# A transformer layer on one core: preparation of weights, tables and class token reorganised inside one program

**Profile.** How to read it: one execution, slowest core, us unless ns; L and a number is a source line. 1 busy time by engine, 2 the same in 40 slices (tenths; PEclk the granted TensorE clock), 3 DMA queues, 4 the chain that set the end, 5 groups by cost and what they waited for, 6 DMA issues and landing times.

```text
span 549.7 us, 11921 instructions
## 1 busy us (share of the span) xinstructions
PE 494.8 (90%) x4664; PEld 455.4 (83%) x4664; DVE 429.7 (78%) x520; ACT 203.4 (37%) x261; POOL 251.0 (46%) x172
## 2 busy tenths in 40 slices
PE   0805997959999999999999999999999999999976
PEld 0302556859999999999999999999999999999965
DVE  5999899977878786867787777778787878786771
ACT  1111444534251625334343525352525244343410
POOL 5838663675171726353443627170716253541301
PEclk9965898979999999999999999999999999999978
DMA  7924200210103031212121220203030212121211
GB/s 295 400 108 154 95 1 10 49 39 11 33 27 78 14 74 35 63 38 48 38 48 38 48 56 30 57 29 76 10 76 21 67 46 48 38 39 39 39 39 39
DMA packets 51670, 34.29 MB, mean 62 GB/s; under 512 B 37536, under 2 KB 46240, under 8 KB 51392
## 3 DMA queue, kind: packets, MB, share of 16 engines
q1 hardware_dynamic: 51648, 33.99, 22.4%
HBM read 21.00 MB, written 12.98 MB: 62 GB/s over the span
## 4 chain that ended last, share of the span: by engine, by line
PE 76%; DVE 6%; ACT 1%; issue 0%; DVEq 0%
PE F L805 35%; PE Q L805 24%; PE T L863 5%; PE T L823 5%; PE HT L832 3%; DVE fl L1061 2%; PE F L875 2%; PE F L886 1%; PE T L888 1%; DVE E L1052 1%; DVE ot L1024 1%; DVE qk L994 1%; DVE ET L1014 0%; DVE mx L1007 0%; DVE E L1008 0%
## 5 line engine op out<-in xcount | busy, mean ns | idle before, releaser
L805 PE MATMUL F<-fh,hh 128*128 128x256 f32 x544 | 112.1, 288 | 1.1 <-ACT hh L763 1.1
L805 PE MATMUL F<-fl,hh 128*128 128x256 f32 x544 | 108.9, 282 | 0.0
L662 POOL TENSOR_TENSOR QA<-qkc,cst 128x1024 f32<-128x1024 f32 x17 | 41.7, 2455 | 128.9 <-DMA qkc<-qk_scratch 128.9
L805 PE MATMUL Q<-wh,hh 128*128 128x256 f32 x408 | 94.3, 298 | 0.0
L805 PE MATMUL Q<-wl,hh 128*128 128x256 f32 x408 | 87.8, 282 | 0.0
L805 PEld LDWEIGHTS F<-fh,hh 128*128 128x128 f32 x544 | 84.4, 192 | 3.4 <-ACT hh L763 1.5
L805 PEld LDWEIGHTS F<-fl,hh 128*128 128x128 f32 x544 | 84.4, 192 | 0.0
L805 PE MATMUL F<-fh,hl 128*128 128x256 f32 x544 | 71.4, 284 | 0.0
L763 ACT ACTIVATE hh<-hw 128x512 fp32r<-128x512 f32 x34 | 21.5, 633 | 132.6 <-DVE hw L1033 131.1
L805 PEld LDWEIGHTS Q<-wh,hh 128*128 128x128 f32 x408 | 67.9, 191 | 1.6 <-DVE wl L1067 0.3
L805 PEld LDWEIGHTS Q<-wl,hh 128*128 128x128 f32 x408 | 68.1, 191 | 0.5
(11 more groups left out here) (142 smaller groups left out, 846.8 us busy)
## 6 DMA issues: line engine op xcount, KB each, us to landing
out_rows<-E SPq DMA_DIRECT2D x64, 128.0 KB
qk_scratch<-qk SPq DMA_DIRECT2D x17, 256.0 KB, 3.2
qkc<-qk_scratch SPq DMA_DIRECT2D x17, 256.0 KB, 2.7
stage<-in_wt SPq DMA_DIRECT2D x2, 2048.0 KB, 13.8
ring<-in_wq SPq DMA_DIRECT2D x8, 512.0 KB, 8.3
wsum<-in_wkv SPq DMA_DIRECT2D x1, 2048.0 KB, 21.2
xc<-in_x SPq DMA_DIRECT2D x32, 64.0 KB, 2.4
lora_a<-in_fa SPq DMA_DIRECT2D x1, 1024.0 KB, 5.0
```

What stands on the lines that cost most here:

```text
L662: g.tensor_tensor(QA[:, :, :, :], qkc[:, 0, :, :].unsqueeze(2).to_broadcast([P, B, R, D]), mask_q.unsqueeze(1).unsqueeze(3).to_broadcast([ ...
L805: m = mm(dst[:, at:at + 256], t[:, k, :], a[:, k, cols.start + at:cols.start + at + 256], start=(n == 0 and at == 0), stop=(n == 3 * K - 1 ...
```

**Timings so far.**

| what | value |
|---|---|
| time, median of 3 | 550.01 us |
| the profiled execution, its time | 551.5 us |
| its span in the trace | 549.7 us |
| TensorE busy | 494.8 us (90%), 4,664 matmuls |
| VectorE busy | 429.7 us (78%) |
| ScalarE busy | 203.4 us (37%) |
| GpSimd busy | 251.0 us (46%) |
| granted TensorE clock, mean | 0.957 |

**Reference program.**

```python
def tok(A_abslog, A_phase, C, L):                    # C is the input x
    A = jnp.exp(A_abslog + 1j * A_phase); dtA = jnp.log(A)
    Cc = (C[..., 0] + 1j * C[..., 1]) * (A - 1.0) / dtA
    K = jnp.exp(dtA[:, :, None] * jnp.arange(L))
    return 2.0 * jnp.einsum('chn,hnl->chl', Cc, K).real
...
h = tok(A_abslog, A_phase, x, 1024)                  # 32 x 64 x 1024, 64 heads
h = concatenate([broadcast(cls_tok), h], axis=1)     # 32 x 65 x 1024
h = h + attention(layernorm(h), Wq, bq, Wk, bk, Wv, bv)   # softmax over the 32 entries of a head, per token
h = h + (layernorm(h) @ W.T + bias + sum_e coeffs[e] * scales[e] * (layernorm(h) @ A[e].T) @ Bf[e].T)
```

**Patch.** The separate preparation block is gone; each engine begins its program with its part of the preparation and goes on to the groups. Weights are copied into PSUM as 14 units of 128 x 1024 (eight of output weights, four of keys and values, two of queries); TensorE adds the experts and subtracts the mean row there with one matmul of a two-row stationary, ScalarE reads the high part out, and VectorE the low part. Tables are made for heads 0 to 31 first, and for 16 and 16 more by GpSimd and ScalarE in steps 2 to 5. The class token is no group of 128 columns any more: one column is broadcast as the stationary, its projection comes first, and its output product moves into the last step. Groups 1 and 2 are projected in the start, and step 1 is empty. Loads are reordered, and step pairs from 7 on are the loop, from 3 on before.

```diff
-        with ExitStack() as early:          # first block: tables for all heads, sums, merge, centre
-            with nc.Block() as block:
...
-                    def merge(k):
-                        dve.wait_ge(lora_done, k + 1)
-                        v.tensor_tensor(stage[:, k, :], stage[:, k, :], banks[k % LORA_BANKS][:, :], ALU.add).then_inc(merged, 1)
...
+UNITS = [("w", 0), ("w", 1), ("w", 2), ("w", 3), ("w", 4), ("w", 5), ("kv", 0), ("kv", 1), ("w", 6), ("kv", 2),
+         ("kv", 3), ("q", 0), ("q", 1), ("w", 7)]
+BANKS = [0, 1, 2, 0, 1, 2, 0, 1, 3, 2, 0, 1, 2, 3]
...
+                def seed(n):                                   # ScalarE
...
+                    if held_by(n) is not None:
+                        act.wait_ge(unit_lo, held_by(n) + 1)
...
+                    a_.activation(bank, src, ACT.Copy).then_inc(seeded, 1)
+                def high(n):
+                    act.wait_ge(unit_done, n + 1)
+                    a_.activation(hi, bank, ACT.Copy).then_inc(unit_hi, 1)
...
+                def expert(n):                                 # TensorE
+                    _, k = UNITS[n]
+                    pe.wait_ge(seeded, n + 1)
+                    for o in range(2):
+                        for q in range(2):
+                            mm(banks[BANKS[n]][:, 512 * o:512 * o + 512], lora_a[:, q, P * k:P * k + P],
+                               lora_b[:, q, 512 * o:512 * o + 512], start=False, stop=False, skip_group_check=True)
+                def less_mean(n):
+                    pe.wait_ge(mean_lo, 1 if kind == "w" else 2)
...
+                        m = mm(banks[BANKS[n]][:, 512 * o:512 * o + 512], neg[:, :], mrow[:, at:at + 512],
+                               start=False, stop=True, skip_group_check=True)
+                    m.then_inc(unit_done, 1)
...
+                def low(n):                                    # VectorE
+                    dve.wait_ge(unit_hi, n + 1)
+                    v.tensor_tensor(lo, bank, hi.bitcast(F32), ALU.subtract).then_inc(unit_lo, 1)
+                def sum_wt(i):
...
+                    v.tensor_reduce(ksum[:, i, :], stage[:, 4 * i:4 * i + 4, :].rearrange("p k n -> p n k"), AX_X, ALU.add).then_inc(ksum_ready, 1)
...
+                def late_first(r):                             # GpSimd, nine operations on 16 heads
...
                 def start():                                   # TensorE
-                    h_by_token(0, 0)
-                    pe.wait_ge(s["queries_split"], 1)
-                    queries_keys_hi(0, 0)
-                    queries_keys_lo(0, 0)
-                    values_first(0, 0)
-                    values_second(0)
+                    setup()
+                    pe.wait_ge(unit_lo, PROJECTED)
+                    cls_by_token()
+                    cls_projected()
                     h_transposed(1, scored=False)
+                    whole(13)
                     h_by_token(1, 1)
                     queries_keys_hi(1, 1)
                     scores(0)
                     queries_keys_lo(1, 1)
                     values_first(1, 1)
+                    values_second(1)
+                    h_transposed(2, scored=True)
+                    h_by_token(2, 0)
+                    pe.wait_ge(unit_lo, PROJECTED + 1)
                     attention(0)
                     attention_turned(0)
-                    values_second(1)
-                    pe.wait_ge(s["output_split"], K - F_LO_POOL)
-                    pe.wait_ge(s["output_split_pool"], 1)
+                    queries_keys_hi(2, 0)
+                    pe.wait_ge(s["otok_read"], 1)
+                    scores(1)
+                    queries_keys_lo(2, 0)
+                    values_first(2, 0)
+                    attention(1)
+                    attention_turned(1)
+                    values_second(0)
...
                 def step(i, u):
...
+                    if attend and not load:                    # the last step
+                        pe.wait_ge(s["cls_ready"], 1)
+                        pe.wait_ge(s["qk_evac"], i + 1)
+                        pe.wait_ge(s["vt_ready"], i + 1)
+                        run(cls_output(0)).then_inc(s["cls_product"], 1)
                     if attend:
                         attention(i)
...
+                    if attend and not load:
+                        run(cls_output(1)[:CLS_SPLIT])
                     if attend:
                         attention_turned(i)
...
+                    if attend and not load:
+                        run(cls_output(1)[CLS_SPLIT:]).then_inc(s["cls_product"], 1)
```

More of the change, by code:

```diff
@@ L48, with held_by @@
 Z_B, Z_A, Z_V, Z_ALL = 0, 16, 24, 32
-HALVES = 2
 RING = 4
[L51 to L62, removed]
+HEAD = 32
+LATE = 16
+ROUNDS = (H - HEAD) // LATE
+UNITS = [("w", 0), ("w", 1), ("w", 2), ("w", 3), ("w", 4), ("w", 5), ("kv", 0), ("kv", 1), ("w", 6), ("kv", 2),
+         ("kv", 3), ("q", 0), ("q", 1), ("w", 7)]
+BANKS = [0, 1, 2, 0, 1, 2, 0, 1, 3, 2, 0, 1, 2, 3]
+OPEN = 3
+PROJECTED = 13
+def held_by(n):
+    before = [m for m in range(n) if BANKS[m] == BANKS[n]]
+    return before[-1] if before else None
+F1_FIRST, F1_SECOND, V_FIRST, CLS_SPLIT = 2, 16, 14, 12
 C_ID, C_PERM, C_MV, C_MQ, C_MK, C_POW = 0, 128, 256, 260, 264, 268
@@ L190, in tower @@
[L190 to L197, removed]
@@ L512, in tower @@
-        htok = [sb(f"htok{i}", [P, K, P]) for i in range(2)]
+            small, z = sb("small", [P, 8, H], F32, early), sb("z", [P, 2, H], F32, early)
+            kv_sum, q_sum = sb("kv_sum", [P, 2 * G * D], F32, early), sb("q_sum", [P, G * D], F32, early)
+            vv = sb("vv", [P, 2, HEAD, 8], F32, early)
+            sb("gap", [P, 128], F32, early)
+            mrow = sb("mrow", [N, 2 * L], F32R, early)
+            arg, turns = sb("arg", [P, HEAD, Z_ALL], F32, early), sb("turns", [P, HEAD, Z_ALL], F32, early)
@@ L513, in tower @@
+            rest, mag = sb("rest", [P, HEAD, Z_ALL], F32, early), sb("mag", [P, HEAD, Z_ALL], F32, early)
+        hw, hh, hl, htok = [], [], [], []
+        for i in range(2):
+            hw.append(sb(f"hw{i}", [P, K, P]))
+            hh.append(sb(f"hh{i}", [P, K, P], F32R))
+            hl.append(sb(f"hl{i}", [P, K, P], F32R))
+            htok.append(sb(f"htok{i}", [P, K, P]))
         E = sb("E", [P, L])
@@ L515, in tower @@
         QA, KB = sb("QA", [P, B, R, D]), sb("KB", [P, B, S, D])
+        pm, pt = sb("pm", [P, R, K, C]), sb("pt", [P, R, K, C])
+        qm = sb("qm", [P, R, 8, 16])
+        xc = sb("xc", [P, 2, R * C])
+        xr, xi = (xc[:, i, :].rearrange("p (r c) -> p r c", r=R) for i in range(2))
+        cls_y = pm[:, :, :, :].rearrange("p r k c -> p (r k c)")
+        qt = pt[:, :, :, :].rearrange("p r k c -> p (r k c)")[:, 0:R * P].rearrange("p (r a b) -> p r a b", r=R, a=8)
         qkc = sb("qkc", [P, 2, B, D])
@@ L522, in tower @@
         bn = sb("bn", [P, 2, 12])
-        var1, rs1, var2, rs2 = (stat[:, i + 4:i + 5] for i in range(4))
+        var1, rs1, var2, rs2, cls_var2, cls_rs2 = (stat[:, i + 4:i + 5] for i in range(6))
+        cls_htok = sb("cls_htok", [P, K, P])
+        c1h, c1l, c2h, c2l = (sb(n, [P, K], F32R) for n in ("c1h", "c1l", "c2h", "c2l"))
+        c2 = sb("c2", [P, K])
         mv1, mv2 = sb("mv1", [P, 2]), sb("mv2", [P, 2])
+        T = ctx.enter_context(nc.psum_tensor("T", [P, L], F32))
+        Q = ctx.enter_context(nc.psum_tensor("Q", [P, L], F32))
@@ new lines, in tower @@
+        HT = ctx.enter_context(nc.psum_tensor("HT", [P, L], F32))
+        F = ctx.enter_context(nc.psum_tensor("F", [P, L], F32))
+        banks = [T, Q, HT, F]
+        O = F[:, 0:B * R * GV].rearrange("p (b r g) -> p b r g", b=B, r=R)
+        OTOK = T[:, 0:256]
+        OT = F[:, 768:1024].rearrange("p (q n) -> p q n", q=2)
+        scratch = [nc.dram_tensor(f"qk_scratch{i}", (2, G, P, D), F32, kind="Internal").ap()
+                   for i in range(2)]
+        GD = G * D
+        ph, al = mode[:, 0, :], mode[:, 1, :]
@@ new lines, in tower, with unit @@
+        t_hi = phr[:, 1, :].bitcast(F32)
+        off = cst[:, C_OFF:C_OFF + 1]
+        power = lambda heads: cst[:, C_POW:C_POW + Z_ALL].unsqueeze(1).to_broadcast([P, heads, Z_ALL])
+        wide = lambda a, hs: a[:, hs].unsqueeze(2).to_broadcast([P, hs.stop - hs.start, Z_ALL])
+        first = slice(0, HEAD)
+        def unit(n):
+            kind, i = UNITS[n]
+            bank = banks[BANKS[n]]
+            if kind == "w":
+                return stage[:, i, :], fh[:, i, :], fl[:, i, :], bank[:, :]
+            ks, at = (slice(2 * i, 2 * i + 2), slice(GD, QKV)) if kind == "kv" else (slice(4 * i, 4 * i + 4), slice(0, GD))
+            return wsum[:, ks, at], wh[:, ks, at], wl[:, ks, at], bank[:, :].rearrange("p (k n) -> p k n", k=ks.stop - ks.start)
@@ new lines, in tower @@
+        modes_in, gate_in, a_in, b_in, small_in, maps_in, wkv_in = (
+            sem(n) for n in ("modes_in", "gate_in", "a_in", "b_in", "small_in", "maps_in", "wkv_in"))
```

(217 more changed lines are left out.)

724 lines of the change are left out of this document (333 added, 391 removed).

**Effect.** The kernel now needs 7.2% more time.

With the change the kernel takes 590.03 us (median of 4, 589.4 to 591.08) beside 550.45 us before: 1.072 times the time, with a 95% interval of 1.0694 to 1.0745. The profiled execution has a span of 588.2 us, before 549.7 us.

A forecast was written before the change was run, and what follows sets the result against it. The prediction took the preparation's chain, not TensorE, to bound the kernel where the change acts. From 550 us it took 24.4 for the earlier start, added 5.5 for the last step and 6 for late tables: 537 us, range 525 to 551.

The forecast's parts named there:

- Late tables: In five steps of the groups: tables made late on GpSimd slow VectorE, costing perhaps 6 us.
- First output pass: Start of the groups: group 1's output starts near 125 us instead of 149.4, 24 us gained.
- The mean row: In the preparation: the row subtracted from the weights is expected at about 40 us.
- The units: Preparation after the mean row: 14 weight pieces, about 33 us with handovers, class token projected near 73 us instead of 90.1.
- From the class token to the first output pass: End of the preparation: first real group and second projected before any output, 52 us allowed, VectorE nearly as loaded as TensorE.
- The last step: End of the kernel: class token's output product moves in, 11.3 us of passes fill a hole; 5.5 us longer.
- The saving at the low clock: In the last step: filling the hole spares some passes at the low clock, counted within the 5.5 us.
- Steady state: The periodic part: 15 groups of 25.9 us each, TensorE nearly always busy; no change counted.
- strongest way to be wrong: Preparation and groups: per-bank chain without overlap, 14 units taking 65 us, late tables stalling VectorE; about 560 us, slower 0.14.

**Why the prediction was wrong.**

Predicted were 537 us and a chance of 0.83 of getting faster; the kernel takes 590.0 us. The main cause of the loss is the late tables, those of heads 32 to 63, which GpSimd and ScalarE now make while the groups run: with them left out, the tables and amplitudes of these heads replaced by zeros, the kernel takes 562.75 us, so they cost 27.3 of the 39.6 us by which it became slower. Of the 53 us between prediction and measurement, about 21 lie in the price of the late tables, about 22 in the start of the groups, which hardly came earlier, and most of the rest in the first interval and in the steady state, which had no term.

1. **Late tables: 6 us predicted, 27.3 us measured.** The step that failed priced them as GpSimd work that slows VectorE in five steps. The rows show a wait instead. GpSimd computes nine operations (14.0 us in one row of its queue, 225.68 to 239.68 us) ahead of a half-microsecond power that scales the next group. VectorE waits 10.9 us for that scale, and because it works in order, the current group's attention waits behind it, and TensorE idles 10.0 us. Over the first five intervals between groups TensorE waits 23.5 us with the late tables and 2.1 us without. The rest is 10 more matmuls in each of two intervals and a lower granted clock, 0.88 and 0.89 over the two longest intervals against 1.00 in an ordinary one; how these two share it wasn't separated. With the same operations put behind the scale, in pieces, and the wait of point 2 moved as well, the kernel takes 570.75 us: 19.3 us come back with no work removed, some 13.5 of them by the new place and the pieces if that wait counts 5.8 us here too (an estimate). GpSimd's mean share, 46% before, said that there was room; it doesn't say where.

2. **A wait put too early: part of the same 27 us.** VectorE waits for the last amplitudes at the beginning of step 6, 7.2 us, though nothing reads them in that step. With only this wait put at the end of the step the kernel takes 584.24 us, 5.8 us less. The prediction gave this wait no term.

3. **First output pass: 24 us earlier predicted, 2.8 us measured** (146.5 us in place of the 149.2 us at which group 1's pass began before; predicted 125). Two of its three terms were mis-sized.
   - The mean row, which is subtracted from all weights, was put at 40 us and stood at 51 us. It hangs on VectorE: two strided reductions of 7.2 us each, and between them eight small operations, six of which take 1.2 to 1.3 us, in place of 0.23, while GpSimd sums keys and values. With the reductions replaced by three additions each, the mean row stands at 41.6 us and the kernel takes 582.3 us, 7.7 us less.
   - The units, pieces of 128 x 1024 weights, were given 33 us, and the 13 of 14 that the class token needs took 41.1. From 55.7 to 78 us TensorE's expert products set the pace, the first of them taking 6.3 us where later ones take 3.6 to 3.7: the granted clock was 0.51 from 40 to 60 us, the lower of its two levels (1.2 GHz), TensorE having been busy 6.7 of the 15 us from 40 to 55, and 1.00 from 62 to 78 us. In the last part ScalarE copies into a bank that VectorE has only just read, and mostly waits 1.35 us. With the copies in another order the class token began 3.65 us earlier. In the one execution that was profiled this reached the end (a span of 584.4 us in place of 588.2); the median of 588.46 us is not clear of the noise.
   - From the class token to the first output pass 52 us were allowed and 54.4 measured: about right.

4. **The last step: 5.5 us longer predicted, 5.55 measured** (24.39 us between its attention and that of the group before, in place of 18.84). The class token's output product does fill the hole, and TensorE no longer waits in this step. The saving at the low clock that the prediction had counted into these 5.5 us shows behind the step: the granted clock from there on is 0.95 in place of 0.77. Counted to the end of the program the difference is 4.5 us, so the mechanism held and the size came out a little better.

5. **Steady state: no change predicted, 0.35 us per group measured** (26.22 in place of 25.88 us, mean of nine), some 4.6 us over the 13 intervals that are ordinary without late tables. TensorE is busy throughout, and five of its most frequent kinds of matmul are listed as 1 to 3 ns longer; it stays so in every variant that was run, and why, no run here shows.

As its strongest way to be wrong the prediction had named 14 units at 5 us each, without overlap, and late tables that stall VectorE, together about 560 us. Both are of the right kind; it made the units its main item, and they were the smaller.

Without late tables the kernel would still be 12.25 us slower than before (562.75 beside 550.5 us on the same chip). By the spans of two profiled executions, 560.2 and 549.7 us, that is: 4.5 us gained up to group 1; lost 5.9 us in the interval after it, 4.6 us in the steady ones, and 5.6 us in the last; and 1.0 us gained at the very end. The 5.9 us had no term in the prediction either: in that interval VectorE waits 3.68 us for GpSimd's bias on the class token's rows, TensorE idles 1.95 us, and it runs the same 271 matmuls as in the next interval in 29.8 us in place of 26.1, at a granted clock of 0.88 in place of 1.00. So a large change of the preparation moved its end little: on the way to the mean row VectorE's chain set that end, with its strided sums and with small operations beside an active neighbour, as the 7.7 us show that plain additions brought back.

**What to carry to other kernels.**

Background work that is to fill an idle engine must stand behind the short operations that others wait for, and in pieces no longer than the gaps (here both were changed together, so neither is shown alone); ask of each queue what comes next in it, not what share of it is idle. A wait on an in-order engine belongs directly ahead of the first operation that needs it. When a serial preparation is rearranged, add up the engine that carries the chain, with what it costs while its neighbour is active, before crediting an earlier start to the rest.

**What the runs showed of the hardware.**

The sum of four rows by one reduction whose innermost steps lie 4 KB apart took 7.2 us for 4,096 elements per partition, where reductions of 1,024 adjacent elements, also four to a sum, took 1.2 us, and three plain additions of 1,024 took 1.22 us each when undisturbed (the same addition took 2.18 us while GpSimd was adding). The Trainium skill, "SBUF — State Buffer", section "Door 1: The DMA port swizzle", says that an access that crosses to another 16-byte line pays a penalty; the trace agrees in direction, at 1.5 times the time per element with the same instruction, and no run here shows that the lines are the reason.

VectorE operations on 64 elements with two inputs in SBUF took 0.23 us alone; while GpSimd was adding, six of eight took 1.18 to 1.31 us, and the other two 0.21 and 0.57 us. The Trainium skill, "GPSIMD Engine Reference", section "1. Specifications", says that GpSimd's access to SBUF is shared with VectorE and contends with its instructions that have two SBUF inputs; the trace agrees, and a one-input operation in the same stretch kept its 0.18 us.

On GpSimd the same 128 x 512 elements took 1.05 us as a product with a broadcast and 1.93 us as an operation with two immediate numbers.
